# Cross-attention on one core: the order of ScalarE's and VectorE's side work in the first units

### Which function is being tuned?

```python
q = heads(x @ to_q_w)                         # (8, 20, 512, 32)
k = heads(ctx @ to_k_w); v = heads(ctx @ to_v_w)   # (8, 20, 77, 32)
p = softmax(q @ k.T / sqrt(32))
out = merge(p @ v) @ to_out_w + to_out_b + x
```

### Which lines change?

ScalarE rounds the tiles of x of an iteration before it moves the value tile of that iteration, and in iteration 4 it moves the queries of unit 7 before the second exponential of unit 6. VectorE makes its two low terms of the output weights one behind the other in iteration 5, ahead of a transposition and two sums that stood between them. No operation is added or taken out.

```diff
@@ ScalarE
                 exponentials(u + 2, 0)
                 if u == WO_UNIT:
                     wo_hi(0)
+
+                    move_queries(u + 3)
                 exponentials(u + 2, 1)
-                move_queries(u + 3)
+                if u != WO_UNIT:
+                    move_queries(u + 3)
                 if u == WO_UNIT:
                     wo_hi(1)
+                for n in x_tiles(u):
+                    x_hi(n)
                 for n in V_IN.get(u, ()):
                     move_v(n)
-                for n in x_tiles(u):
-                    x_hi(n)
@@ VectorE
                 if u == WO_UNIT + 1:
-                    wo_lo(WO_DVE[0])
+                    for k in WO_DVE:
+                        wo_lo(k)
                 if unit(u + 1):
                     transpose(u + 1, 1)
-                inverse_sums(u + 2, 0)
-                if u == WO_UNIT + 1:
-                    wo_lo(WO_DVE[1])
-                inverse_sums(u + 2, 1)
+                for i in range(2):
+                    inverse_sums(u + 2, i)
```

### What did one profiled run look like?

One profiled execution on the slowest core, in us unless ns is written; L12 is line 12 of the kernel. 1 busy time (PEld: TensorE's weight loads), 2 busy tenths in 40 slices (PEclk: granted clock), 3 DMA queues, 4 the chain that ended last, 5 costly groups with the idle time before them and its releaser, 6 DMA issues.

```text
span 462.3 us, 15313 instructions
## 1 busy us (share of the span) xinstructions
PE 455.1 (98%) x6833; PEld 380.0 (82%) x6833; DVE 317.1 (69%) x486; ACT 180.3 (39%) x302; POOL 198.7 (43%) x165
## 2 busy tenths in 40 slices
PE   8999999989999999999999999999999999999997
PEld 8999898878768788878888788878888788887886
DVE  5862273766987777767777677767777677776623
ACT  6864132544733333434343343433344343322300
POOL 3000023665846554465545654455544654344310
PEclk9999999999999999999999999999999999999999
DMA  8994211222733234332433234323442333111513
GB/s 302 368 323 164 59 59 32 78 74 76 246 97 87 91 113 120 94 89 94 128 109 88 69 117 139 93 69 97 126 123 71 89 92 91 57 47 48 179 74 115
DMA packets 32524, 53.02 MB, mean 115 GB/s; under 512 B 5195, under 2 KB 12843, under 8 KB 32427
## 3 DMA queue, kind: packets, MB, share of 16 engines
q1 hardware_dynamic: 32458, 52.05, 35.8%
HBM read 39.96 MB, written 13.70 MB: 116 GB/s over the span
## 4 chain that ended last, share of the span: by engine, by line
PE 95%; DVE 2%; DMA 1%; POOL 1%; ACT 1%; issue 0%; SPq 0%
PE psum L627 59%; PE psum L685 12%; PE psum L662 9%; PE psum L615 8%; PE psum L571 7%; DMA work<-wk 1%; DVE work L488 1%; DVE smax L486 1%; DVE arena L473 1%; POOL arena L338 1%; DVE work L505 0%; ACT arena L375 0%; DVE ssum L494 0%; ACT arena L420 0%; ACT queries L401 0%
## 5 line engine op out<-in xcount | busy, mean ns | idle before, releaser
L627 PE MATMUL psum<-arena 128*128 128x512 f32 (+1 forms) x1215 | 285.5, 391 | 2.2 <-POOL arena L338 1.2
L627 PEld LDWEIGHTS psum<-arena 128*128 128x128 f32 x1215 | 222.7, 188 | 50.8 <-issue 1.9
L326 POOL TENSOR_TENSOR work<-work,ssum 128x616 f32<-128x616 f32 x80 | 97.8, 1227 | 141.1 <-DVE ssum L496 141.1
L505 DVE STREAM_TRANSPOSE work<-work 128x640 f32<-128x640 f32 x80 | 67.1, 840 | 42.3 <-PE psum L685 41.4
L397 ACT ACTIVATE work<-work 128x616 f32<-128x616 f32 x80 | 57.7, 721 | 91.5 <-DVE work L488 91.5
L486 DVE TENSOR_REDUCE smax<-psum 128x8 f32<-128x616 f32 x80 | 63.6, 795 | 22.4 <-PE psum L662 22.4
L332 POOL TENSOR_TENSOR arena<-attention,arena 128x512 fp32r<-128x512 f32 x39 | 50.5, 1295 | 53.5 <-ACT arena L413 53.5
L411 ACT ACTIVATE attention<-psum 128x512 f32<-128x512 f32 x39 | 23.3, 597 | 121.8 <-PE psum L685 121.8
L488 DVE TENSOR_TENSOR work<-psum,smax 128x616 f32<-128x616 f32 x80 | 64.0, 800 | 2.7
L685 PE MATMUL psum<-work,values 32*32 32x128 f32 x3840 | 59.4, 278 | 1.1 <-ACT queries L401 1.1
L494 DVE TENSOR_REDUCE ssum<-work 128x8 f32<-128x616 f32 x80 | 59.9, 749 | 0.0
(11 more groups left out here) (23 smaller groups left out, 123.4 us busy)
## 6 DMA issues: line engine op xcount, KB each, us to landing
xstage<-xT SPq DMA_DIRECT2D x37, 256.0 KB, 4.3
io<-xT SPq DMA_DIRECT2D x35, 256.0 KB, 3.8
outT<-io SPq DMA_DIRECT2D x35, 256.0 KB, 2.8
values<-v_scratch SPq DMA_DIRECT2D x96, 40.0 KB
work<-wk SPq DMA_DIRECT2D x8, 320.0 KB, 4.5
work<-wv SPq DMA_DIRECT2D x8, 320.0 KB, 5.3
work<-ctxT SPq DMA_DIRECT2D x8, 308.0 KB, 4.4
work<-xT SPq DMA_DIRECT2D x8, 256.0 KB, 3.6
```

The source lines that it names most:

```text
L326: nc.gpsimd.tensor_tensor(p, p, rows8(ssum, i).unsqueeze(3).broadcast_to([P, TT, 2, KEYS]), ALU.mult).then_inc(norm_done, 1)
L505: nc.vector.transpose(pT[:, i, :, :].rearrange("p t n -> p (t n)"), half_prob(u, i)).then_inc(tr_done, 1)
L627: last = nc.tensor.matmul(psum[:, bank, cols], w[:, a, k, m * P:(m + 1) * P], moving[:, c, k, cols], start=(k == 0 and i == 0), stop=(k == ...
```

### How long did it take before?

| what | value |
|---|---|
| median of 3 runs | 463.7 us (463.67 to 464.67) |
| profiled execution, its own time | 464.32 us |
| profiled span | 462.3 us |
| TensorE busy | 455.1 us (98%) |
| VectorE busy | 317.1 us (69%) |
| GpSimd busy | 198.7 us (43%) |
| ScalarE busy | 180.3 us (39%) |
| share of TensorE in the chain that ended last | 95% |
| granted TensorE clock | 1.000 |

### What was predicted before the run?

TensorE, busy for 98% of the span, was taken to bound the kernel. The terms 1.1 + 0.2 + 0.7 - 0.25 = 1.75 us came off 463.7, giving 462.0 us, with a range of 461.3 to 463.1.

### Faster or slower?

The edit saved 0.53% of the run time.

| | before | after |
|---|---|---|
| time, median of 7 runs | 464.01 us (463.67 to 465.4) | 462.05 us (461.61 to 462.48) |
| profiled span | 462.3 us | 460.4 us |
| TensorE busy | 455.1 us | 455.1 us |

The ratio of the times is 0.9947, with a 95% interval of 0.993 to 0.9964: faster by 0.5%, or 1.96 us. The forecast was 462.0 us.

The account below looks back on a forecast made before the run.

Parts of the forecast that it names:

- The first wait: TensorE's wait for the low term of x's fifth tile: rounding x first removes it nearly whole, 1.1 of 1.18 us.
- the three recorded waits: TensorE's short waits in the first third, 1.18, 1.10 and 0.70 us: all that can be won, 2.98 us together.
- Moving unit 7's queries first: At TensorE's 1.10 us wait for unit 7's queries: ScalarE moves them before an exponential, gaining 0.2 us.
- The second low term made early: At TensorE's wait for VectorE's second low term: made straight behind the first, it ends before TensorE asks, gaining 0.7 us.
- 0.25 us come back ahead of scores(8): Unit 8's scores wait for VectorE's output tile 0, so 0.25 to 0.3 us return as a new wait.
- The late exponential: Held back, it delays unit 6's normalisation and GpSimd's output-weight low terms; output tile 0 waits longer: 464.4 us; slower 0.03.

### Why was the prediction right in its time, and where its terms were off?

The main cause of the 1.96 us is ScalarE's rounding of x ahead of the value tiles. Put into the kernel before by itself, it took 1.36 us off the trace and the time from 464.67 to 463.1 us. VectorE's two low terms of the output weights in a row, by themselves, took off 0.59 us of the trace. Together that is 1.95 of the 1.97 us by which the traces differ.

- **The first wait goes nearly whole, 1.1 us.** Right, the wait of 1.18 us for GpSimd's low term of x: queries(5) starts 1.19 us sooner after queries(4), without a wait. GpSimd, which had stood still until ScalarE had moved a value tile, subtracts right behind its normalisation. With x rounded ahead in iteration 0 alone the 1.18 us stayed, so it is the order in iteration 1 that made them.
- **Only the three recorded waits can be won.** This step failed. Another 0.20 us came from queries(4), ahead of which TensorE's row in the trace had no releaser. ScalarE's copy of attend(1), which frees the bank, had queued behind three tiles of x: it started at 86.96 and now starts at 86.64 us. With x rounded ahead in iteration 0 alone, this step of TensorE's took 2.47 instead of 2.67 us. And one more wait stood in output tile 0, at part 2, as said below.
- **Moving unit 7's queries first gives 0.2 us.** attend(5) does start 0.18 us sooner after queries(5), but it wins nothing that stays. The failed step is that this gain was added to the next. Behind attend(5) TensorE comes to part 2 of the output weights, and VectorE had that ready only some time behind GpSimd's own part 3 (the pair ended 1.42 us behind it in each of the five traces that have it in a row); neither moved with attend(5). With the queries put back behind the exponential in the kernel after, VectorE's work lay within 0.01 us of where it was, counted from attend(1). An undisturbed trace of that kernel is missing; but the other two parts of the change, each alone, make 1.95 of the 1.97 us, which leaves 0.02 us for this one.
- **The second low term made early gives 0.7 us.** Right in kind, wrong in size. The wait for part 4, the second low term, goes, and alone that was worth 1.00 us: attend(6) came that much nearer to attend(5). The forecast took the 0.70 us of the matmuls' row for all the waiting in output tile 0. In the kernel before, the 30 matmuls of queries(8) and that tile took 122.96 to 131.43, 8.47 us; in the kernel after with GpSimd kept out of VectorE's way, which has no wait there, they took 7.02. So the waits cost 1.45 us: 0.99 at part 4 (8.47 - 7.48, the time with the low terms in a row alone) and 0.46 at part 2, which stands in the row of weight loads only, as 0.57 us. The wait at part 2 was not removed and cost 0.71 us in the kernel after (7.73 - 7.02), where TensorE came there 0.18 us sooner behind queries(5) and VectorE did not. So only 0.75 of the 1.00 us were won there. These are the rows of the kernel before, TensorE's matmuls and then GpSimd and VectorE:

```profile
122.96 6.88 PE L627 MATMUL psum<-arena 128*128 128x512 f32 x27
...
131.43 1.49 PE L685 MATMUL psum<-work,values 32*32 32x128 f32 x96
...
125.86 1.57 POOL L343 TENSOR_TENSOR arena<-arena 128x640 fp32r<-128x640 f32 x1
129.87 1.69 POOL L326 TENSOR_TENSOR work<-work,ssum 128x616 f32<-128x616 f32 x1 [2.43 <-DVE ssum L496]
...
126.19 1.93 DVE L473 TENSOR_TENSOR arena<-arena 128x640 fp32r<-128x640 f32 x1
```

- **0.25 us come back ahead of scores(8).** Right in kind and a little small: 0.35 us in the kernel after, 0.39 with the low terms alone. VectorE adds up output tile 0 from 130.07 to 130.82, and the scores start at 130.97.
- **The late exponential could delay unit 6's normalisation and end at 464.4 us.** It did not: VectorE's second sum of unit 6 starts at 119.41 instead of 120.58, which is sooner by 1.17 us where all around it is sooner by 1.26.

The sum had 1.1 + 0.2 + 0.7 - 0.25 = 1.75 us. The traces have 0.20 + 1.19 + 0.18 + 0.75 - 0.35 = 1.97. That the sum is near is in part luck: the 0.2 us for the queries, which did not stay, and the 0.20 us at queries(4), which were missed, balance. The time itself is nearer still by luck, since the sum started from 463.7 us, where seven runs gave 464.01: 1.96 us off 463.7 would be 461.7 us, not 462.05.

What remained of the waiting in output tile 0 has a cause that the prediction did not name. In the kernel before VectorE's first subtraction took 1.93 us and its second 0.77. The first was issued while GpSimd ran a subtraction of its own, and ended 0.7 us after it. With GpSimd's part 3 made earlier in the kernel after and nothing of GpSimd's beside VectorE's pair but the end of it, the pair took 1.64 instead of 2.88 us, and both remaining waits went, 1.04 us in all. The Trainium skill, SBUF — State Buffer, Who interferes with whom, says that a VectorE instruction with two inputs in SBUF contends with a GpSimd instruction that reads SBUF, and that the order of issue decides which of them blocks. The traces agree: VectorE's pair took 2.88 us when issued 0.10 us into GpSimd's subtraction and 1.64 us when issued 1.36 us into it, and ended 1.42 us behind GpSimd's end both times. The other way round, GpSimd's normalisation that was issued 0.16 us behind VectorE's second subtraction took 1.69 us (the row at 129.87 above) instead of the 1.22 us of the others near it.

### What carries over to other kernels?

Follow each wait of the bounding engine back through two engines: the releaser (GpSimd) was idle too, behind work of a third (ScalarE) that nobody needed yet, and reordering that third engine won most of the time. Gains at waits that follow one another do not add up if the later one is tied to another engine's schedule; ask of each wait whether its releaser moves when the earlier one goes. Compare start to start rather than by idle time, read TensorE's row of weight loads beside its matmuls, and look at what GpSimd runs when VectorE issues a subtraction of two SBUF tiles.

### What was not expected of the hardware?

- **The granted clock can fall at a wait of a microsecond.** In the kernel with x ahead in iteration 0 alone the granted clock fell to 0.50 (1.2 GHz) right behind the 1.18 us wait, which had followed the small matmuls of attend and scores, and stayed there for 3.4 us; the queries behind it took 1.6 us more. Of the 31 runs of the kernel before in the two sessions of experiments 11 have a mean clock of 0.996 and spans of 463.7 to 464.7 us, where the others have 462.3 to 463.3. In the kernels that keep the 1.18 us wait it was 8 of 20, in those without it and with the queries moved first 0 of 17. With unit 7's queries put back in the kernel after it was 3 of 6; in its trace the clock fell 2.1 us behind the end of the wait of 1.10 us, while small matmuls ran. With x ahead alone, where that wait is 1.20 us, it was 0 of 5. So what decides stays open, and that the 1.18 us wait is the cause is not shown. Medians of the kernel before hold some of this; the 1.97 us are from traces at full clock.
- **The matmuls' row understates a wait of TensorE.** The matmuls of queries(8) and output tile 0 took 8.47 us in the kernel before, 7.73 in the kernel after, 7.48 with the low terms alone and 7.02 with GpSimd out of the way. Against the last, the waits cost 1.45, 0.71 and 0.46 us. The matmuls' row has 0.70 us, 0.36 and none of it; the row of weight loads has 1.71, 0.78 and 0.57 us, a little too much.
